# Attention loop: next rows and query halves made in the third unit, one query copy moved behind exponentials

### Which function is being tuned?

```python
def _L1_xattn_ref(hidden_states, attention_mask, adapter, Wq, Wk, Wv, Wo, gate):
    q = split_heads(hidden_states @ Wq, q_len)
    k = split_heads(hidden_states @ Wk, q_len)
    v = split_heads(hidden_states @ Wv, q_len)
    q = q * cos + _rotate_half(q) * sin
    k = k * cos + _rotate_half(k) * sin
    scores = jnp.einsum('bhqd,bhkd->bhqk', q, k) * inv_sqrt_d + attention_mask
    w = jax.nn.softmax(scores, axis=-1)
    attn_output = jnp.einsum('bhqk,bhkd->bhqd', w, v)
    a_k = split_heads(adapter @ Wk, adapter_len)
    a_v = split_heads(adapter @ Wv, adapter_len)
    a_scores = jnp.einsum('bhqd,bhkd->bhqk', q, a_k) * inv_sqrt_d
    a_scores = jnp.tanh(gate) * jax.nn.softmax(a_scores, axis=-1)
    attn_output = attn_output + jnp.einsum('bhqk,bhkd->bhqd', a_scores, a_v)
    return attn_output.transpose(0, 2, 1, 3).reshape(bsz, q_len, hid) @ Wo
x = x + _L1_xattn_ref(_layernorm(x), mask_Bx1xSxS_fk0, ctx_2048, Wq, Wk, Wv, Wo, gate)   # x is 16 x 128 x 512
```

### What was edited?

Four items move to another unit of their engine's program; no instruction is added, removed or resized. ScalarE's `high_x` goes from unit 1 to unit 2, its `high` of the queries from unit 3 to the front of unit 2, and its `copy_stack` of the queries' first half from the end of unit 4 to unit 5, behind the exponentials that open that unit. VectorE's `normalise` goes from unit 0 to unit 2 and its `low` of the queries from unit 3 to unit 2.

```diff
--- before.py
+++ after.py
@@ -1168,8 +1168,6 @@
                             copy_oT(b2, u // 2)
                         if u == 0 and b0:
                             copy_qk(b0, 0, q_done, q_out, q_rot)
-                        if u == 1 and following:
-                            high_x(act, following)
                         if u == 1 and b0:
                             copy_qk(b0, 1, k_done, k_out, k_rot)
                             act.wait_ge(w_loaded, b0.at(16, 16))
@@ -1185,14 +1183,16 @@
                             nc.scalar.activation(logits[:, bass.ds(b4.at(1), 1), :].rearrange("p a e -> p (a e)"),
                                                  bank[BO[0]][:, 0:E], ACT.Copy).then_inc(lg_out, 1)
                         if u == 2 and b0:
+                            high(b0, 0, rot[0][:], q_rot, tq_done, q_hi)
                             high(b0, 2, bank[BGEN[1]][:].rearrange("p (h d) -> p h d", d=HD), ak_done, ta_done, ak_hi)
-                        if u == 3 and b0:
-                            high(b0, 0, rot[0][:], q_rot, tq_done, q_hi)
+                        if u == 2 and following:
+                            high_x(act, following)
                         if u == 3 and b1:
                             copy_stack(b1, 1, tk_done)
                         if u == 4 and b0:
                             copy_v(b0, 0, v_done, v_out)
                         if u == 5 and b0:
+                            copy_stack(b0, 0, tq_done)
                             high(b0, 1, rot[1][:], k_rot, tk_done, k_hi)
                         if u == 6 and b0:
                             copy_v(b0, 1, av_done, av_out)
@@ -1207,8 +1207,6 @@
                             wait(act, wo_done, b3.at(1))
                             nc.scalar.activation(oTp[0][:].rearrange("p k t -> p (k t)"), bank[BGEN[0]][:], ACT.Copy)\
                                 .then_inc(otr_hi, 1)
-                        if u == 4 and b0:
-                            copy_stack(b0, 0, tq_done)
                         if u == 6 and b0:
                             copy_stack(b0, 2, ta_done)
                 run_steps(act, 5, step, large=True, begin=1)
@@ -1305,11 +1303,13 @@
                         if u == 0 and b1:
                             copy_stack(b1, 2, ta_done)
                             low(b1, 1, rot[1][:], k_hi, tk_done, k_lo)
-                        if u == 0 and following:
+                        if u == 2 and following:
                             b = following
                             if b.i is None and b.off == 2:
                                 dve.wait_ge(p3_rstd, 1)
                             normalise(dve, b)
+                        if u == 2 and b0:
+                            low(b0, 0, rot[0][:], q_hi, tq_done, q_lo)
                         if u == 0 and b4:
                             b = b4
                             dve.wait_ge(p4_rstd, b.at(1, 1))
@@ -1338,8 +1338,6 @@
                             nc.vector.tensor_copy(ve4[:], st4[:, 0:1])
                             l4(nc.vector.bn_aggr(mv4[:], st4[:]))
                             nc.vector.tensor_scalar(ve4[:], mv4[:, 1:2], LN_EPS, None, ALU.add).then_inc(p3_done, 1)
-                        if u == 3 and b0:
-                            low(b0, 0, rot[0][:], q_hi, tq_done, q_lo)
                         if u == 3 and b4:
                             dve.wait_ge(p4_xT, b4.at(1, 1))
                             wait(dve, lg_done, b4.at(1))
```

### Where does the old version spend its time?

One profiled execution on the slowest core, in us unless ns is written; L12 is line 12 of the kernel. 1 busy time (PEld: TensorE's weight loads), 2 busy tenths in 40 slices (PEclk: granted clock), 3 DMA queues, 4 the chain that ended last, 5 costly groups with the idle time before them and its releaser, 6 DMA issues. The chain is left out here.

```text
span 1093.8 us, 25117 instructions
## 1 busy us (share of the span) xinstructions
PE 894.7 (82%) x8732; PEld 530.0 (48%) x8732; DVE 765.0 (70%) x1499; ACT 675.9 (62%) x1174; POOL 538.3 (49%) x616
## 2 busy tenths in 40 slices
PE   4766779999966799999999999999999997734920
PEld 3443334444432456655665566556655664414710
DVE  5889787888841566777778677768776877445526
ACT  5786956667733467766776677667766775501610
POOL 2443480000035557566856775677567653414750
PEclk9878999999988899999999999999999998855975
DMA  9973020000009011001110111011001000044659
GB/s 304 366 234 106 1 77 1 0 0 0 1 17 335 26 36 35 27 21 46 36 35 19 44 34 34 19 44 34 24 30 44 26 22 13 12 143 148 210 234 382
DMA packets 56496, 87.97 MB, mean 80 GB/s; under 512 B 7152, under 2 KB 29680, under 8 KB 55408
## 3 DMA queue, kind: packets, MB, share of 16 engines
q1 hardware_dynamic: 50288, 70.35, 19.0%
q0 software_dynamic: 3840, 12.59, 3.4%
q10 hardware_dynamic: 2304, 4.20, 1.0%
HBM read 59.06 MB, written 27.79 MB: 79 GB/s over the span
## 5 line engine op out<-in xcount | busy, mean ns | idle before, releaser
L1037 POOL TENSOR_TENSOR sm<-sm,mx 128x512 f32<-128x512 f32 x128 | 130.4, 1040 | 128.8 <-DVE mx L1237 128.8
L1111 ACT ACTIVATE pT<-bank 128x512 f32<-128x512 f32 x256 | 139.9, 603 | 40.6 <-PE bank L1384 34.3
L1232 DVE TENSOR_TENSOR sm<-bank,amask 128x512 f32<-128x512 f32 x128 | 82.4, 685 | 45.6 <-PE bank L1370 44.9
L1242 DVE TENSOR_REDUCE mxa<-bank 128x4 f32<-128x512 f32 x128 | 82.1, 683 | 15.6 <-PE bank L1370 15.0
L649 POOL TENSOR_TENSOR rr<-sc,root 128x1 f32<-128x1 f32 x16 | 8.8, 551 | 163.0 <-DVE sc L751 163.0
L1105 ACT ACTIVATE sm<-sm 128x512 f32<-128x512 f32 x128 | 77.7, 638 | 10.6 <-POOL sm L1037 10.2
L1413 PE MATMUL bank<-pT,vaug 128*32 128x128 f32 x2048 | 83.3, 281 | 0.0
L262 PE MATMUL bank<-attn_w,xTp 128*128 128x512 f16 x192 | 75.0, 390 | 10.1 <-ACT qkf L1122 7.5
L1237 DVE TENSOR_REDUCE mx<-sm 128x4 f32<-128x512 f32 x128 | 81.2, 677 | 0.0
L1400 PE MATMUL bank<-ident_f,sm 128*128 128x128 f32 x512 | 72.6, 283 | 8.5 <-ACT sm L1105 8.1
L263 PE MATMUL bank<-attn_w,xTp 128*128 128x512 f16 x192 | 74.4, 387 | 0.0
(11 more groups left out here) (298 smaller groups left out, 2370.2 us busy)
## 6 DMA issues: line engine op xcount, KB each, us to landing
yrows<-oad SPq DMA_DIRECT2D x32, 256.0 KB, 2.9
attn_w<-yrows SPq DMA_DIRECT2D x16, 512.0 KB, 8.6
w_raw<-experts_dram SPq DMA_DIRECT2D x16, 288.0 KB, 2.9
wsplit<-w_two SPq DMA_DIRECT2D x16, 288.0 KB, 2.1
w_all<-wsplit SPq DMA_DIRECT2D x2, 2304.0 KB, 12.3
x<-x_dram SPq DMA_DIRECT2D x16, 256.0 KB, 8.7
ctxT<-ctxT_dram SPq DMA_DIRECT2D x16, 256.0 KB, 6.1
raw<-ffn_gate_dram SPq DMA_DIRECT2D x4, 1024.0 KB, 9.6
```

The lines of the kernel that those rows point to most:

```text
L1037: nc.gpsimd.tensor_tensor(sm4[n % 4][:], sm4[n % 4][:], bc(mx4[n % 4][:].rearrange("p (h a) -> p h a", a=1), [P, 4, P]), ALU.subtract).the ...
L1111: nc.scalar.activation(pT[n % 4][:].rearrange("p h q -> p (h q)"), bank[BP[n % 2]][:], ACT.Copy if n < 8 else ACT.Exp).then_inc(t_out, 1)
L1232: nc.vector.tensor_tensor(sm4[n % 4][:], bank[BS[n % 2]][:].rearrange("p (h k) -> p h k", h=4), bc(amask[b.p][:].rearrange("p (a k) -> p a ...
L1242: nc.vector.tensor_reduce(mxa[:, e, 4 * u:4 * u + 4], bank[BS[e]][:].rearrange("p (h k) -> p h k", h=4), AX, ALU.max)\
```

### How fast was the old version?

| what | value |
|---|---|
| time, median of 3 runs | 1091.02 us (1087.83 to 1092.33) |
| the profiled execution's own time / its span | 1095.58 / 1093.8 us |
| busy in the span: PE, DVE, ACT, POOL | 894.7 (82%), 765.0 (70%), 675.9 (62%), 538.3 (49%) us |
| busy from 329 to 880 us (551 us): PE, DVE, ACT, POOL | 519.20, 385.65, 378.41, 357.00 us |
| busy from 560 to 600 us (40 us): PE, DVE, ACT, POOL | 38.40, 30.70, 28.97, 26.03 us |
| granted TensorE clock, 329 to 880 / 560 to 600 us | 0.98 / 1.00 of full speed |

### Did it help?

Faster: a run takes 0.9% less time than it did.

The changed kernel took 1080.78 us (median of 5 runs, 1079.98 to 1082.73) against 1091.24 us for the kernel before in the same runs (1087.83 to 1092.33). The ratio is 0.991 with a 95% interval of 0.9893 to 0.9928: 10.5 us faster.

A forecast was written before the change was run, and what follows sets the result against it. TensorE was taken to bound the attention loop, busy 38.40 of 40 us, so only its waits could be won. 0.8 + 0.2 us over 12 steps, less 1 us, gave 1091 - 11 = 1080 us, range 1072 to 1089 us.

The forecast's parts named there:

- the wait would close: Attention loop, TensorE's turn of the keys: without the normalisation ahead of the output's low half, some 0.8 us a step closes.
- the low half ready about 1.4 us earlier: VectorE in the loop: without the next rows' 1.49 us normalisation ahead, the attention output's low half is ready about 1.4 us earlier.
- the exponentials: Loop, ScalarE: earlier maxima and running ahead of the 1.03 us queries' copy close TensorE's steady wait, about 0.2 us a step.
- the edge steps: Loop steps outside the steady part; they hold part of TensorE's 8.1 us wait for exponentials; the sum counted 12 steady steps.
- The sum: Loop: 0.8 + 0.2 = 1.0 us a step over 12 steady steps is 12 us, less 1 us: 1091 - 11 = 1080 us.
- taken off for new waits: Whole forecast: 1 us subtracted from the 12 us gain for small new waits.
- The gap of 2.51 us on VectorE in the third unit: Unit 2: VectorE's idle 2.51 us receives 2.75 us or less; overflow a few tenths, staying ahead of the residual add.
- The strongest way to a slower kernel: Loop: queries' copy 1.03 us late, residual add delayed 0.5 us; net 0.7 us lost in 12 to 16 steps, about 1101 us.

### Why was the prediction right?

**The main cause: one item's place in VectorE's queue.** The kernel became 10.5 us faster mainly because VectorE no longer normalises the next rows ahead of the low half of the attention output, for which TensorE's turn (transpose) of the keys waited. The prediction said that this normalisation, 1.49 us in the step read, delayed that half, that the turn waited some 0.8 us a step for it, and that the wait would close. It did. With only the next rows moved, that wait fell from 10.2 to 2.3 us, the one for exponentials stayed (8.1 and 8.3 us), the loop (15 steps, measured from the first to the last copy of the context's high half) lost 7.3 us, and the kernel took 1084.01 us, ratio 0.9939 (0.9918 to 0.9961). That it is the order and not the third unit is shown by a kernel that keeps the normalisation in the first unit and makes the output's low half ahead of it: the wait is gone, and the kernel took 1079.4 us, ratio 0.9918 (0.9887 to 0.9949). That is as fast as the whole change (ratio 0.991), by one item moved.

**A step that came out short.** The prediction had the low half ready about 1.4 us earlier. In every second steady step of the changed kernel it was: by 1.40 us in the one at 605 us. In the others it came less early, by 0.87 us in the one at 570 us, because the normalisation of the finished rows, which stood behind the one that left, grew from 0.94 to 1.49 us in its place: it now ran beside the GpSimd instruction of 1.72 us (`rot`) beside which the other had run. TensorE had waited 0.90 us there, so the wait closed with nothing to spare, and that it did so was luck. With the low half made ahead of both normalisations, it was ready 2.34 us before the turn.

**The second cause: the exponentials.** The prediction gave them 0.2 us a step, by the earlier maxima and by the copy of queries that moves behind them, 2.4 us in 12 steps. In the steady stretch that is what came: 2.4 us before (430 to 855 us), none after (420 to 840 us). The whole loop gave more, 8.1 to 3.6 us, because its first steps gained too (3.0 us before and 0.8 us after, up to 430 us); the last steps did not. The prediction left the edge steps out, so this term of its sum was too small. With the queries' moves alone the loop lost 4.0 us and the kernel took 1087.77 us, ratio 0.998 (0.9968 to 0.9992). Both moves are needed. With the copy put back in front, the waits for exponentials stayed at 8.7 us and the loop lost nothing over the rows alone (533.2 and 533.7 us). With the halves put back, TensorE's wait for the copy rose from 1.1 to 3.8 us, and the loop took 532.7 us where the whole change took 529.2.

**The sum.** It counted 0.8 us in 12 steps, 9.6 us, for the output's low half, and 8.3 us came: the longest of these waits, in the last steps, only fell from 1.9 to 1.7 us. The exponentials gave 4.5 us instead of 2.4. The wait for the adapter's maxima, which the sum left out, fell by 1.1 us. One microsecond was taken off for new waits; those for the normalised output, for the turned probabilities and for the copied stacks rose by 1.5, 0.5 and 0.3 us, 2.3 us in all. The forecast of 1080 us met 1080.78 us because these misses went opposite ways, which is luck in the number and not in the mechanism.

**The gap and the way to a slower kernel.** The gap of 2.51 us on VectorE in the third unit was said to receive 1.49 + 1.26 = 2.75 us at most and to overflow by tenths. In one step it received 0.83 + 0.94 = 1.77 us and kept 0.56 us idle in front of its next item; in the step behind it, it received 1.29 + 1.21 = 2.50 us and kept none. In both the residual add behind it still waited for TensorE, 0.95 and 0.96 us, so it was not delayed, as forecast. The strongest way to a slower kernel, the copy of queries late by its own 1.03 us in every step, was priced too high: even with the halves put back, where the exponentials come later, TensorE waited 1.9 us for it in ten steps from 420 to 840 us, 0.19 us each.

### What carries over to other kernels?

When the busiest engine waits for one item of another engine, read what stands ahead of that item in the other engine's queue and who needs those: an item that nobody needs before a much later unit belongs behind it, however much idle time that engine has elsewhere. If one item is waited for, moving that item forward can do as much as moving the others away: here one moved item brought what five did. Two moves can be worth next to nothing alone and something together, if one makes an input early and the other frees the engine that uses it; try them apart and together. To price an item in its new place, look at what the other engines do there, and at what the item behind it will take over: an item that leaves a queue need not give back its whole length. Measure the loop itself, since the code outside it wanders (in seven profiles the loop began between 321.5 and 328.5 us), and measure it to the last item of its last stage: the first to the last instance of an early line leaves out the steps in which the pipeline empties, and here these held 2.9 us.

### What did the runs show of the hardware?

The same normalisation, 128 x 512 float32 from SBUF, took from 0.54 to 1.49 us; its median was 1.387 us in the kernel before and 0.829 us after the move, where most of the steady steps took 0.83 and 1.29 us in turn. Its length followed GpSimd's work: 0.54 to 0.55 us in the two instances of the kernel before that ran beside no GpSimd instruction. Before: GpSimd, the instruction beside the normalisation that ran from 576.30 to 577.79 us:

```profile
575.79 1.72 POOL L1025 TENSOR_TENSOR rot<-qkf,rope 128x512 f32<-128x512 f32 x1
```

After: GpSimd, the one beside the normalisation that ran from 573.07 to 573.90 us:

```profile
572.45 1.16 POOL L1053 TENSOR_TENSOR xs<-l4x,xs 128x512 f16<-128x512 f32 x1 [0.16 <-POOL rot L1025]
```

The GpSimd instructions end at 575.79 + 1.72 = 577.51 and 572.45 + 1.16 = 573.61 us, and the normalisation ends 0.28 and 0.29 us later; so it does, by 0.28 to 0.29 us, in all 14 instances of the kernel before that began while a GpSimd instruction ran. It ends as if it had waited for GpSimd's whole instruction. Why it then needs less than the 0.54 us that it takes alone is not shown. The Trainium skill, page "SBUF — State Buffer", section "Who interferes with whom", says that VectorE and GpSimd share a pair of SBUF ports, that a `tensor_scalar` in a two-port mode takes the pair for the whole instruction, and that the one that comes second is blocked fully; the two ends above agree with it.
